# Values of four groups by seven block products for eight, made ahead of the attention rounds

### What is the reference?

```python
x = L0_attn_hidden_states                              # 2 x 512 x 512
x = x + 0.5 * _L0_ffn_ref(_layernorm(x, axis=-1), ...)   # 512 -> 1792 -> 512, silu(gate) * up
x = x + _L0_attn_ref(_layernorm(x, axis=-1), w_qkv, w_o)
x = x + 0.5 * _L0_ffn_ref(_layernorm(x, axis=-1), ...)

# attention: 32 heads of 128 in 8 groups of 4; each group has one key and one value head
q = qkv[..., :NH * D].reshape(B, S, NKV, G, D)
k = qkv[..., NH * D:NH * D + NKV * D].reshape(B, S, NKV, D)
v = qkv[..., NH * D + NKV * D:].reshape(B, S, NKV, D)
scores = jnp.einsum('bqhgd,bkhd->bhgqk', q, k) * scale    # plus a causal bias by the root of the distance
attn = jax.nn.softmax(scores + bias[None], axis=-1)
out = jnp.einsum('bhgqk,bkhd->bqhgd', attn, v).reshape(B, S, NH * D)
return out @ w_o
```

### What was edited?

The values of groups 0 to 3 leave `project_v` and are made by seven block products for eight, 14 products (`VALUE_MIX`) of six matmuls each: two units, of 128 tokens in each token half. Weight block sums (`value_sums`) are made on VectorE before the last pair of the first feed-forward; ScalarE keeps an unsplit copy of the normalised rows (`keep_rows`), VectorE makes their block sums (`mix_value_tokens`), and both split them. The second panel of value weights arrives earlier, and its low part is made on GpSimd. Two rounds are written out ahead of the loop, in which TensorE makes keys of group 0 and queries of group 1 first, puts the first four products between the scores of group 0, and the last ten behind keys and turned queries of group 1. In rounds 0 and 1 keys and turned queries of the coming group come ahead of output projection and weighted values. The output panels of group 0 are split later. Groups 4 to 7 stay with `project_v`.

```diff
-             12: [("q", 0, 0), ("q", 0, 1), ("v", 0), ("d", 6), ("k", 0)]}
+             12: [("q", 0, 0), ("q", 0, 1), ("v", 0), ("v", 1), ("d", 6), ("k", 0)]}
+VALUE_MIX = [(0, 1), (1, 1), (0, 2), (1, 2), (0, 6), (1, 6), (0, 7), (1, 7), (0, 5), (1, 5), (0, 4), (1, 4), (0, 3), (1, 3)]
+MIXED_GROUPS = 4
...
-    outs = [("o", i, 0), ("o", i, 1)] if 0 < i < NG - 2 else []
-    keys = [("k", g // 2)] if g % 2 == 0 and g < NG else [("o", 0, 0), ("o", 0, 1)] if i == -2 else []
-    values = [("v", g // 2)] if g % 2 == 0 and g < NG else []
+    outs = [("o", i, 0), ("o", i, 1)] if 0 <= i < NG - 2 else []
+    keys = [("k", g // 2)] if g % 2 == 0 and g < NG else []
+    values = [("v", g // 2)] if g % 2 == 0 and MIXED_GROUPS <= g < NG else []
...
-    jobs = [("q", 0), ("qt", 0), ("k", 0), ("v", 0), ("q", 1), ("k", 1), ("v", 1)]
+    jobs = [("q", 0), ("k", 0)]
     for g in range(2, NG):
-        jobs += [("q", g), ("qt", g), ("k", g), ("v", g)]
+        jobs += [("q", g), ("qt", g), ("k", g), ("v", g)] if g >= MIXED_GROUPS else [("q", g), ("k", g), ("qt", g)]
...
+        def value_x(unit):
+            return pt_bank[unit][:, 0:2 * P]
+
+        def value_z(unit):
+            return pt_bank[unit][:, 2 * P:]
+
+        def value_y(unit):
+            return pj_bank[unit][:, 0:2 * P]
+
+        def bank_of(kind, g):
+
+            if (kind, g) == ("qt", 1):
+                return o_bank
+            if (kind, g) in (("qt", 0), ("q", 1), ("k", 1)):
+                return y_bank
+            return pj_bank[JOB[kind, g] % 2]
...
+            pool.wait_ge(mixed_done, mixed(WINO[-1], *MIX[-1]))
+            pool.wait_ge(s4_low_done, len(WINO) + 1)
+            low(("v", 1))
...
+            pool.wait_ge(xn_done, 2 * QT)
+            pool.wait_ge(sums_high_done, 2 * len(WINO) + 2)
+            pool.tensor_tensor(vs_lo[:, :, :, :], s12[:, :, :, :, :].rearrange("p s m k n -> p s (m k n)").rearrange(
+                "p s (k n) -> p s k n", k=2), f(vs_hi[:, :, :, :]), ALU.subtract).then_inc(s12_low_done, 1)
...
+            def keep_rows(idx):
+
+                a = idx % QT
+                act.wait_ge(n_lo_done, rows_to(idx))
+                for psum, ks in turn_parts(idx):
+                    src = psum[:, :].rearrange("p (k t r) -> p k t r", k=KT, t=QT)[:, ks, :, :]
+                    ins = act.copy(by_block(n_whole)[:, ks, :, a, :], src)
+                ins.then_inc(n_kept, 1)
+
+            def value_sums_high(which):
+
+                act.wait_ge(sums_done, 4 * len(WINO) + (2, 4)[which])
+                if which == 0:
+                    act.wait_ge(mixed_done, mixed(WINO[-1], *MIX[-1]))
+                    src = s12[:, :, :, :, :].rearrange("p s m k n -> p s (m k n)").rearrange("p s (k n) -> p s k n", k=2)
+                    act.copy(vs_hi[:, :, :, :], src).then_inc(sums_high_done, 1)
+                else:
+                    act.wait_ge(h_done, NC)
+                    act.copy(vs4_hi[:, :, :], halves(s4[:, :, :, :])).then_inc(sums_high_done, 1)
+
+            def value_tokens_high(n):
+                if n == 0:
+                    act.wait_ge(y_done, QT)
+                act.wait_ge(tokens_mixed, 2 * n + 6)
+                act.copy(vt_hi[:, 2 * n:2 * n + 2, :, :], vt_full[:, 2 * n:2 * n + 2, :, :]).then_inc(t_high_done, 1)
+
+            def value_seed(unit):
+                act.wait_ge(value_mixed_done, value_mixed(unit, 1))
+                act.wait_ge(*((k_lo_done, 1) if unit else (q_rows_done, 2)))
+                act.copy(value_y(unit), value_x(unit)).then_inc(value_copied, 1)
+
+            def value_first_high(unit):
+                act.wait_ge(value_mixed_done, value_mixed(unit, 2))
+                if unit == 0:
+                    act.wait_ge(tokens_mixed, 8)
+                act.copy(v_hi[0][:, unit, :], value_x(unit)).then_inc(value_hi_done, 1)
+
+            def value_copies(i):
+
+                for unit in range(2):
+                    act.wait_ge(value_mixed_done, value_mixed(unit, i))
+                    if i == 6:
+                        act.copy(v_early[unit][:, :], value_y(unit)).then_inc(value_copied, 1)
+                    else:
+                        late = v_late if unit == 0 else v_last[1]
+                        act.copy(late[:, :], value_z(unit)).then_inc(value_copied, 1)
+
+            def value_last_high():
+                act.wait_ge(value_mixed_done, value_mixed(0, 3))
+                act.copy(v_hi[0][:, 2, :], value_y(0)).then_inc(value_hi_done, 1)
+                act.wait_ge(value_mixed_done, value_mixed(1, 3))
+                act.copy(v_last[0][:, :], value_y(1)).then_inc(value_last_done, 1)
+
+            def seed_outputs():
+                act.wait_ge(k_lo_done, 2)
+                act.wait_ge(x_added, 1)
+                act.copy(y_bank[:, :], x_own[:, :]).then_inc(y_seeded, 1)
+
+            def second_values_high():
+                for n, src in enumerate((v_early[0], v_early[1], v_late)):
+                    act.wait_ge(value_added, 4)
+                    act.copy(v_hi[1][:, n, :], src[:, :]).then_inc(value_hi_done, 1)
...
+            n_high(QT)
+            n_high(QT + 1)
+            keep_rows(QT)
+            n_high(QT + 2)
             q_copy(0)
             n_high(2 * QT - 1)
+            high(("q", 1, 0))
             q_high(0)
-
-            for i in ROUNDS:
+            high(("q", 1, 1))
+            k_high(0)
+            keep_rows(QT + 1)
+            keep_rows(QT + 2)
+            keep_rows(QT + 3)
+            q_copy(1)
+            value_tokens_high(0)
+            value_seed(0)
+            value_seed(1)
+            exp(0, 3)
+            exp(0, 2)
+            value_first_high(0)
+            value_tokens_high(1)
+            value_first_high(1)
+            exp(0, 1)
+            exp(0, 0)
+            k_high(1)
+            q_high(1)
+            value_copies(6)
+            value_copies(7)
+            for panels in round_panels(-1):
+                for panel in panels:
+                    high(panel)
+            value_last_high()
+
+            for i in ROUNDS[2:]:
                 early, queries, outs, keys, values = round_panels(i)
                 for panel in early:
                     high(panel)
-                if i >= 0:
-                    pt_high(i, 0)
-                if -1 <= i < NG - 1:
+                pt_high(i, 0)
+                if i < NG - 1:
                     exp(i + 1, 3)
                     exp(i + 1, 2)
-                if i >= 0:
-                    pt_high(i, 1)
-                if i == -1:
-                    q_copy(1)
+                pt_high(i, 1)
                 if i == 0 or i >= NG - 2:
                     pt_high(i, 2)
-                if -1 <= i < NG - 1:
+                if i < NG - 1:
                     exp(i + 1, 1)
                     exp(i + 1, 0)
                 if 0 < i < NG - 2:
                     pt_high(i, 2)
-                if 0 <= i < NG - 2:
+                if i < NG - 2:
                     q_copy(i + 2)
-                if i == -1:
-                    for panel in queries:
+                if i == 0:
+                    second_values_high()
+                    seed_outputs()
+                for panel in queries:
+                    high(panel)
+                if i + 2 < MIXED_GROUPS:
+                    k_high(i + 2)
+                    q_high(i + 2)
+                    for panels in (outs, keys, values):
+                        for panel in panels:
+                            high(panel)
+                    o_high(i)
...
+            def value_sums():
+                first, second = (raw[NUMBER["v", n] % RING][:, :].rearrange("p (k n) -> p k n", k=KT) for n in range(2))
+                s1, s2 = (halves(s12[:, n, :, :, :]) for n in range(2))
+                done = 4 * len(WINO)
+                for n in range(2):
+                    dve.wait_ge(raw_in[NUMBER["v", n] % RING], 16 * (NUMBER["v", n] // RING + 1))
+                dve.wait_ge(s12_low_done, len(WINO))
+                dve.tensor_tensor(s1, second[:, 0:2, :], second[:, 2:, :], ALU.add).then_inc(sums_done, 1)
+                dve.wait_ge(sums_done, done + 1)
+                dve.tensor_tensor(s2, s1, first[:, 0:2, :], ALU.subtract).then_inc(sums_done, 1)
+                dve.tensor_tensor(second[:, 0:2, :], first[:, 0:2, :], second[:, 0:2, :],
+                                  ALU.subtract).then_inc(sums_done, 1)
+                dve.wait_ge(sums_done, done + 2)
+                dve.tensor_tensor(halves(s4[:, :, :, :]), first[:, 2:, :], s2, ALU.subtract).then_inc(sums_done, 1)
+
+            def value_s4_low():
+                dve.wait_ge(sums_high_done, 2 * len(WINO) + 1)
+                dve.wait_ge(h_lo_done, NC)
+                dve.tensor_tensor(vs4_lo[:, :, :], halves(s4[:, :, :, :]), f(vs4_hi[:, :, :]),
+                                  ALU.subtract).then_inc(s4_low_done, 1)
+
+            def mix_value_tokens(n):
```

(244 more changed lines are left out.)

107 lines of the change are left out of this document (57 added, 50 removed).

### Where does the old version spend its time?

How to read it: one execution, slowest core, us unless ns; L and a number is a source line. 1 busy time by engine, 2 the same in 40 slices (tenths; PEclk the granted TensorE clock), 3 DMA queues, 4 the chain that set the end, 5 groups by cost and what they waited for, 6 DMA issues and landing times.

```text
span 293.5 us, 4631 instructions; the slowest of 8 cores (290.3 to 293.5 us)
## 1 busy us (share of the span) xinstructions
PE 287.1 (98%) x1722; PEld 254.9 (87%) x1722; DVE 191.3 (65%) x363; ACT 183.1 (62%) x364; POOL 130.9 (45%) x76
## 2 busy tenths in 40 slices
PE   7799999999999999999999999999999999999996
PEld 7698889898989999878989898898989898878885
DVE  4669999688695958873463635374546548367763
ACT  2357656456473756357785777758866758686741
POOL 3500024133333300239786097846956474479400
PEclk9799999999999999999999999999999999999999
DMA  6962443404242428202563338372756456258901
GB/s 156 310 216 72 147 141 137 143 9 143 74 143 74 143 71 284 77 0 100 190 190 127 113 107 284 113 221 91 253 155 202 157 145 213 74 149 248 299 22 36
DMA packets 12407, 42.78 MB, mean 146 GB/s; under 512 B 1376, under 2 KB 1632, under 8 KB 12384
## 3 DMA queue, kind: packets, MB, share of 16 engines
q1 hardware_dynamic: 12384, 42.47, 45.6%
HBM read 42.21 MB, written 0.26 MB: 145 GB/s over the span
## 4 chain that ended last, share of the span: by engine, by line
PE 95%; DMA 3%; ACT 0%; SPq 0%; DVE 0%; issue 0%
PE bank L1194 18%; PE bank L1195 18%; PE bank L1196 18%; PE bank L1296 6%; PE bank L1297 6%; PE bank L1298 6%; PE bank L1423 3%; DMA raw<-w_gu_dram 3%; PE bank L1458 3%; PE bank L1463 2%; PE bank L1459 2%; PE bank L1251 2%; PE bank L1438 1%; PE bank L1446 1%; PE bank L1382 1%; PE bank L1440 1%
## 5 line engine op out<-in xcount | busy, mean ns | idle before, releaser
L472 POOL TENSOR_TENSOR wq_lo<-raw,wq_hi 128x1024 fp32r<-128x1024 f32 x14 | 33.9, 2441 | 26.5 <-ACT wq_hi L564 24.5
L472 POOL TENSOR_TENSOR c_lo<-raw,c_hi 128x1024 fp32r<-128x1024 f32 x4 | 11.5, 2878 | 49.7 <-ACT c_hi L564 49.7
L1194 PE MATMUL bank<-d_hi,h_hi 128*128 128x512 f32 (+1 forms) x72 | 28.4, 394 | 0.0
L1195 PE MATMUL bank<-d_lo,h_hi 128*128 128x512 f32 (+1 forms) x72 | 27.8, 386 | 0.0
L1196 PE MATMUL bank<-d_hi,h_lo 128*128 128x512 f32 (+1 forms) x72 | 27.7, 384 | 0.0
L1023 DVE TENSOR_TENSOR pt_lo<-bank,pt_hi 128x512 fp32r<-128x512 f32 (+2 forms) x24 | 13.2, 555 | 13.1 <-ACT pt_hi L687 12.8
L1006 DVE CUSTOM_DVE_ANT_0 scores<-bank,dist 128x512 f32<-128x512 f32 (+3 forms) x32 | 14.4, 486 | 11.4 <-PE bank L1196 11.4
L678 ACT ACTIVATE scores<-scores,neg_max 128x512 f32<-128x512 f32 (+3 forms) x32 | 17.8, 557 | 6.3 <-DVE neg_max L1006 6.2
L472 POOL TENSOR_TENSOR gu_lo<-raw,gu_hi 128x1024 fp32r<-128x1024 f32 x6 | 16.5, 2764 | 7.2 <-ACT gu_hi L564 7.2
L1194 PE MATMUL bank<-wv_hi,n_hi 128*128 128x256 f32 x64 | 18.2, 284 | 0.0
L1196 PE MATMUL bank<-wv_hi,n_lo 128*128 128x256 f32 x64 | 18.1, 283 | 0.0
(11 more groups left out here) (244 smaller groups left out, 1010.9 us busy)
## 6 DMA issues: line engine op xcount, KB each, us to landing
raw<-w_gu_dram SPq DMA_DIRECT2D x23, 512.0 KB, 4.6
raw<-w_q_dram SPq DMA_DIRECT2D x16, 512.0 KB, 4.6
raw<-w_o_dram SPq DMA_DIRECT2D x16, 512.0 KB, 4.7
raw<-w_d_dram SPq DMA_DIRECT2D x14, 512.0 KB, 4.6
raw<-w_v_dram SPq DMA_DIRECT2D x4, 512.0 KB, 4.0
raw<-w_k_dram SPq DMA_DIRECT2D x4, 512.0 KB, 4.2
x_others<-x_dram SPq DMA_DIRECT2D x3, 256.0 KB, 7.8
raw<-w_gu_dram SPq DMA_DIRECT2D x2, 256.0 KB, 5.9
```

Of the source, the lines that this page charges most:

```text
L472: pool.tensor_tensor(lo, raw[w % RING][:, :], f(hi), ALU.subtract).then_inc(low_pool_done, 1)
L1194: pe.matmul(dst, w_hi, m_hi, start=first, stop=False)
L1195: pe.matmul(dst, w_hi, m_lo, start=False, stop=False)
```

### How long did it take before?

| what | before |
|---|---|
| time, median of 3 runs | 293.46 us (292.81 to 295.07) |
| time of the profiled execution | 295.21 us |
| its span, slowest core | 293.5 us (the others 290.3 to 291.8) |
| TensorE (PE) busy | 287.1 us, 98% |
| VectorE (DVE) busy | 191.3 us, 65% |
| ScalarE (ACT) busy | 183.1 us, 62% |
| GpSimd (POOL) busy | 130.9 us, 45% |
| DMA | 42.78 MB, mean 146 GB/s |

### What happened to the run time?

The edit cost 1.6% of the run time.

| | before | changed |
|---|---|---|
| time, median | 293.28 us | 298.3 us (298.15 to 298.53, 4 runs) |
| ratio to before | 1 | 1.0160, 95% interval 1.0117 to 1.0204 |
| the same, measured again beside other runs of before | 293.92 us | 299.11 us, ratio 1.0203 (1.0157 to 1.0248) |
| spans of the profiled execution | 290.3 to 293.5 us | 293.8 to 296.7 us |
| PE / DVE / ACT / POOL busy | 287.1 / 191.3 / 183.1 / 130.9 us | 287.9 / 208.0 / 190.4 / 128.2 us |

The change made the kernel 1.6 to 2.0% slower. The forecast was 293.1 us, at most 295.1.

A forecast was written before the change was run, and what follows sets the result against it. TensorE was taken to bound the kernel, busy 5.00 of 5.00 us at full clock where the change acts. Sum: 293.46 - 1.4 (fewer matmuls) + 0.3 (small waits) + 0.7 (end of round 0) = 293.1 us, range 291.6 to 295.1.

The forecast's parts named there:

- Twelve matmuls of 0.12 us, 1.4 us saved: Value products of groups 0 to 3: 84 matmuls replace 96 on TensorE, worth 1.4 us, all of it on the path.
- The weight sums in VectorE's idle time, at no cost: Before the last pair of the first feed-forward: the added weight sums were expected to fit into VectorE's idle time.
- ScalarE nearly full in the opening rounds: Turned rows to round 0: about 8 us of added copies on ScalarE, already busy 4.61 and 4.14 us of five.
- The prediction's way to be slower: Both opening rounds: ScalarE falls behind, products and scores each wait for it, 4 us in all, ending at 296 us.
- The end of round 0: Scores of group 2 wait about 1 us behind ScalarE's and VectorE's work; counted as 0.7 us, the least trusted place.
- 0.3 us of waits at the turned rows and the queries of group 1: Waits of 0.1 to 0.3 us each expected at these two places; the sum adds 0.3 us.

### Why was the prediction wrong?

**The main cause.** The changed kernel took 298.3 us for 293.3 because TensorE waits three times in rounds 1 and 2 of attention, 1.05, 0.78 and 2.13 us, 5.1 us lost between starts, and because behind the last wait the granted clock falls to the lower level on some cores, for another 1.6 us; in all eight executions the slowest core was one of these. Against it stand the 1.4 us that twelve matmuls fewer save. The waits come from the new orders of ScalarE and VectorE. The block products alone do not bring them: with three orders changed, one panel given to GpSimd and one wait added to GpSimd, and every product and copy kept, the kernel took 294.56 us beside 299.11 us for the changed one on the same chip (ratios to before 1.0036 and 1.0203).

**Twelve matmuls of 0.12 us, 1.4 us saved: right on TensorE.** Sixty of the new matmuls took 7.27 us, and the opening rounds, with 84 in place of 48, grew by 4.5 us where 4.3 to 4.4 were due. No wait in the opening rounds eats the saving. It never reached the end of the kernel, though, in any run.

**The weight sums in VectorE's idle time, at no cost: right.** TensorE starts the keys of group 0 at 127.1 to 128.4 us, and before at 127.3 to 128.8 us on the seven cores at full clock.

**ScalarE nearly full in the opening rounds: wrong as a worry.** The prediction's way to be slower was ScalarE falling behind there. It was busy 3.90 and 3.96 us of five in the two windows read, and TensorE lost 0.1 us in the two rounds. A high busy share of ScalarE did not tell where the wait would be.

**The end of round 0, about 1 us for k_hi, k_lo and q_lo (keys and queries of group 2) behind two query panels: right.** The wait came there, with the engines named, and was 1.05 us. The sum took only 0.7 of it "with some doubt"; the start-to-start loss was 1.24 us.

**The step that failed: the sum counted one wait of the new order, where the order holds three.** The change also puts the low part of the output (o_lo) behind the panel splits, last in VectorE's round, and its high part (o_hi) last in ScalarE's. The diff shows it, and the prediction did not follow it. VectorE works in order, so the biases of the next group's scores stand behind that o_lo; TensorE, with two score banks, cannot go on without them. This cost a wait of 0.78 us in round 1. In the next round it was 2.13 us, since the output projection, put behind the keys, frees the weights late (ScalarE waits 1.90 us for them), and one low part takes 2.58 us where 1.2 is usual, beside GpSimd's. With o_lo of group 0 alone put behind the biases, the first of the two waits was gone on all cores; with that of group 1 put there and one panel given to GpSimd, the second was.

**The clock was no term of the sum.** It stood at full speed in every window of the opening rounds that the prediction read. After the wait of 2.13 us it was 0.66 in one window of 5 us on the slowest core and 1.00 on another with the same wait. With the wait filled with matmuls that nobody reads, none of 32 core executions had the lower clock, where 15 and 18 of 32 had it, and the ratio to before was 1.011 in place of 1.016 and 1.020. The Trainium skill, in "TensorE: Matmul & The Clock Gate", section "HAM oscillation — how this bites in real kernels", describes a kernel whose work starts again at half clock after each of its waits for data; these traces agree that a wait can cost twice, but show it on some cores only. The kernel before had it to be read: its slowest core waits 2.17 us in the first feed-forward, has a clock of 0.66 in the five us behind it, and ends 1.7 us after the next slowest.

**0.3 us of waits at the turned rows and the queries of group 1: not found.** The profile lists no wait of TensorE on any core from 16 us up to the late score of group 2, at about 160 us.

**What stays open.** With the orders mended the kernel still is 0.4% slower than before, where 0.5% faster was due: 2.0 us more by the medians, 2.5 by the ratio. Part of this is again one order: ScalarE splits a value panel ahead of o_hi and waits up to 1.39 us for its DMA, and TensorE up to 1.56 us for what follows; the one core of the profiled execution without waits in these rounds has them 0.5 us shorter than before. Whether moving that panel would bring the 1.4 us to the end was not tried. Nor was the change of VectorE's and ScalarE's orders made without the panel given to GpSimd, and why the clock falls on one core and not on another with the same wait is not known.

### What carries over to other kernels?

When a change takes matmuls out of a stretch that other engines hid behind, write down for each engine the new order around the first use of each shared buffer, and price every instruction that now stands ahead of one that TensorE needs; 1.4 us saved lost to 5.1 us of such waits. Moving work to an engine with idle time can cost more than it frees: with one more panel of 2.4 us on GpSimd, and VectorE a little earlier, four instructions of 1.3 us in all took 8.6. Keep a wait of TensorE short or filled, since a wait of 2.1 us also took 1.6 us of clock on about half of the core executions, and the slowest core sets the time.

### What did the runs show of the hardware?

- Short VectorE instructions whose operands lie in SBUF wait for GpSimd instructions to end, one for one: the four scalings of a group's probabilities took 1.28 us where GpSimd left a gap, 3.48 us on some cores (in the kernel before too), and 8.3 to 9.8 us with GpSimd busy without a gap. The Trainium skill, in "SBUF — State Buffer", section "Who interferes with whom", says that the engine that issues first holds the shared pair for its whole instruction and the other blocks fully, and counts tensor_scalar among the operations that can take it; the traces agree.
- The contention differs between cores of one execution: 1.28 us and a span of 291.8 us on one core, 5.99 us and 292.9 us on a second, 9.77 us and 298.4 us on a third, all with the three orders changed and one panel more on GpSimd. The mean of a group of instructions hides it; spans by core show it.
- An idle time of 2.13 us on TensorE was followed by the lower clock (matmuls of 512 columns 0.42 us apart instead of 0.23, for 3 to 4 us) on three of eight cores in one execution, on four in another, and on 33 of 64 core executions in all. With idle times of 3.8 to 3.9 us in the profiled execution all 32 core executions had it, and with 2.3 us of matmuls in the wait none of 32 had it.
